# Whole-number FFN weights in float32r against a two-part input, in a 16-sequence transformer kernel

### What does this kernel compute?

```python
SCALE = 1.0 / 127.0
wg, wu, wd = (w.astype(x.dtype) * SCALE for w in (w_gate, w_up, w_down))   # 384x128, 384x128, 128x384
gate = jnp.einsum('bsd,hd->bsh', x, wg)
up = jnp.einsum('bsd,hd->bsh', x, wu)
h = jax.nn.silu(gate) * up
return jnp.einsum('bsh,dh->bsd', h, wd)

x = x + L0_attention(xn) + L0_mla_and_moe(xn)
xn = layernorm(x)
x = x + L1_attention(xn) + L1_ffn(xn)
```

### Which lines change?

The weights of gate and up are kept as whole numbers in float32r. x1T is split: ScalarE copies it rounded to float32r, GpSimd subtracts that from x1T and writes the rest in float32r. Each projection is two full-width matmuls, one per part, into the same bank. The factor 1/127 goes into the scale of the tanh, and the two others into the down weights.

```diff
-        wgu = sb("wgu", [P, 2 * FF1])
+        wgu = sb("wgu", [P, 2 * FF1], F32R)
+        x1_parts = sb("x1_parts", [P, 2, SEQ], F32R)
...
             def ff_up(b, c):            # tensor
+                if c == 0:
+                    pe.wait_ge(sig["x1_rest"], total(b, "x1_rest"))
                 for j in range(2):
-                    dense(misc_bank(b, "ff_gate" if j == 0 else "ff_hid", c + 1), P,
-                          wgu[:, FF1 * j + P * c:FF1 * j + P * c + P], x1T[:], "ff_ps")
+                    m = misc_bank(b, "ff_gate" if j == 0 else "ff_hid", c + 1)
+                    weights = wgu[:, FF1 * j + P * c:FF1 * j + P * c + P]
+                    pe.matmul(m[:], weights, x1_parts[:, 0, :], start=True, stop=False)
+                    pe.matmul(m[:], weights, x1_parts[:, 1, :], start=False, stop=True).then_inc(sig["ff_ps"], 1)
...
-                    v.tensor_scalar(wgu[:], wi[:, 0:2 * FF1], 1.0 / 127.0, None, ALU.mult).then_inc(setup_dve, 1)
-                    v.tensor_scalar(wd[:].rearrange("p c d -> p (c d)"), wi[:, 2 * FF1:3 * FF1], 1.0 / 127.0, 0.5,
+                    v.tensor_scalar(wgu[:], wi[:, 0:2 * FF1], 1.0, None, ALU.mult).then_inc(setup_dve, 1)
+                    v.tensor_scalar(wd[:].rearrange("p c d -> p (c d)"), wi[:, 2 * FF1:3 * FF1], 1.0 / 127.0, 0.5 / 127.0 ** 2,
                                     ALU.mult, ALU.mult).then_inc(setup_dve, 1)
...
             def turn(b, what):          # scalar
-                for reader in {"xn": ("a_ps",), "x1": ("b_ps", "ff_ps"),
+                for reader in {"xn": ("a_ps",), "x1": ("b_ps", "ff_ps", "x1_rest"),
...
+                if what == "x1":
+                    act.wait_ge(sig["x1_T"], total(b, "x1_T"))
+                    act.activation(x1_parts[:, 0, :], x1T[:], ACT.Copy).then_inc(sig["x1_first"], 1)
...
-                act.activation(th, misc[SPARE["ff_gate", c + 1]][:], ACT.Tanh, scale=0.5) \
+                act.activation(th, misc[SPARE["ff_gate", c + 1]][:], ACT.Tanh, scale=0.5 / 127.0) \
...
+            def x1_rest(b, what):       # gpsimd, at the table's place of "turn"
+                if what == "x1":
+                    pool.wait_ge(sig["x1_first"], total(b, "x1_first"))
+                    if not b.first:
+                        pool.wait_ge(sig["ff_ps"], total(b.prev, "ff_ps"))
+                    pool.tensor_tensor(x1_parts[:, 1, :], x1T[:], x1_parts[:, 0, :], ALU.subtract) \
+                        .then_inc(sig["x1_rest"], 1)
```

More of the change, by code:

```diff
@@ L29 @@
 BF16 = mybir.dt.bfloat16
+F32R = mybir.dt.float32r
 I32 = mybir.dt.int32
@@ L369, in kernel_program @@
                 ("res0_ready", 1), ("turned_xr", 1), ("turned_xn", 1), ("turned_r2", 1), ("turned_x1", 1),
-                ("xr_T", 1), ("xn_T", 1), ("r2_T", 1), ("x1_T", 1),
+                ("xr_T", 1), ("xn_T", 1), ("r2_T", 1), ("x1_T", 1), ("x1_first", 1), ("x1_rest", 1),
                 ("mq_ps", 2), ("mk_ps", 2), ("rope_dve", 4), ("mq_full", 1), ("mk_full", 1),
@@ L1422, in _ @@
                             x2_norm=x2_norm, gate=gate, scatter=scatter, gather=gather,
-                            x1_norm=x1_norm, res0_start=res0_start, res1_start=res1_start),
+                            x1_norm=x1_norm, res0_start=res0_start, res1_start=res1_start, turn=x1_rest),
                  ordered(LATE["POOL"]))
```

### Where does the old version spend its time?

The page is one execution under the profiler, slowest core; times in us unless marked ns, Lnnn a source line. Parts: engine busy times, 40 slices in busy tenths (PEclk is TensorE's granted clock), DMA queues, the critical chain, the costliest instruction groups (busy, mean ns, idle before and its releaser), DMA issues. The chain is left out here.

```text
span 2813.9 us, 121706 instructions
## 1 busy us (share of the span) xinstructions
PE 2628.6 (93%) x51440; PEld 1437.3 (51%) x51440; DVE 2305.2 (82%) x6003; ACT 1727.4 (61%) x3522; POOL 791.1 (28%) x1369
## 2 busy tenths in 40 slices
PE   5969999999999999999999999999999999999958
PEld 2435454645546465464645546464554646546432
DVE  5758879798898979889797988979889897988825
ACT  1725756666576666757666575766657566675725
POOL 4132422223241222423223242222324122242110
PEclk7979999999999999999999999999999999999987
DMA  3041221403112041221304122140312214132120
GB/s 98 7 125 36 79 76 32 125 25 108 55 59 89 26 135 30 89 73 36 113 25 123 43 77 79 31 125 25 110 52 67 81 29 133 29 90 73 34 71 6
DMA packets 168048, 191.30 MB, mean 68 GB/s; under 512 B 24614, under 2 KB 150736, under 8 KB 167504
## 3 DMA queue, kind: packets, MB, share of 16 engines
q1 hardware_dynamic: 163408, 175.12, 20.4%
q0 software_dynamic: 4096, 8.40, 1.0%
HBM read 84.18 MB, written 16.25 MB: 36 GB/s over the span
## 5 line engine op out<-in xcount | busy, mean ns | idle before, releaser
L1208 ACT ACTIVATE probs<-bank 128x512 f32<-128x512 f32 x2688 | 1463.7, 599 | 678.2 <-PE bank L615 670.6
L966 DVE TENSOR_REDUCE mx<-bank 128x1 f32<-128x512 f32 x2048 | 1281.2, 682 | 62.4 <-PE bank L615 49.3
L971 DVE CUSTOM_DVE_ANT_0 bank<-bank,mask 128x128 f32<-128x128 f32 (+3 forms) x1024 | 478.5, 517 | 109.2 <-PE bank L615 101.7
L615 PE MATMUL bank<-kp_B,qp_B 72*32 72x512 bf16 x4096 | 439.9, 390 | 18.5 <-DVE mx L966 9.2
L615 PE MATMUL bank<-qp_B,kp_B 74*32 74x512 bf16 x4096 | 413.5, 382 | 3.1 <-ACT probs L1208 1.7
L615 PE MATMUL bank<-qp_A,kp_A 74*32 74x512 bf16 x4096 | 408.5, 380 | 6.8 <-DVE mx L966 6.2
L615 PE MATMUL bank<-kp_A,qp_A 72*32 72x512 bf16 x4096 | 394.8, 381 | 12.4 <-DVE mx L966 7.5
L615 PE MATMUL bank<-kp_M,qp_M 72*32 72x128 bf16 (+3 forms) x4096 | 318.4, 311 | 32.0 <-DMA kp_M<-parts_k 23.5
L1353 POOL TENSOR_SCALAR nms<-mx 128x16 bf16<-128x16 f32 x192 | 39.5, 206 | 1087.1 <-DVE mx L971 509.6
L615 PE MATMUL bank<-qp_M,kp_M 74*32 74x128 bf16 (+3 forms) x4096 | 297.5, 302 | 20.0 <-DVE mx L966 15.2
L736 PE MATMUL pv<-probs,vv_B 128*32 128x512 f32 x2048 | 274.8, 594 | 1.2 <-ACT probs L1208 1.0
(11 more groups left out here) (167 smaller groups left out, 3286.4 us busy)
## 6 DMA issues: line engine op xcount, KB each, us to landing
wxs<-wx SPq DMA_DIRECT2D x112, 578.0 KB, 4.1
qp_M<-parts_q SPq DMA_DIRECT2D x144, 128.0 KB
kp_M<-parts_k SPq DMA_DIRECT2D x144, 128.0 KB
qp_A<-parts_q SPq DMA_DIRECT2D x144, 128.0 KB
qp_B<-parts_q SPq DMA_DIRECT2D x144, 128.0 KB
xp<-xq SPq DMA_DIRECT2D x16, 448.0 KB, 7.3
kp_A<-parts_k SPq DMA_DIRECT2D x144, 32.0 KB
xs<-x SPq DMA_DIRECT2D x16, 256.0 KB, 3.0
```

What stands on the lines that cost most here:

```text
L615: ins = pe.matmul(dst[at:at + n], lhsT[:, at:at + n], rhs, start=start, stop=stop, tile_position=(0, at))
L966: v.tensor_reduce(mx[:, g % 2, at:at + 1], s1[BANK[a, g, u]][:], AX.X, ALU.max) \
L971: v.tensor_tensor_reduce(bank[:, 0:keys], bank[:, 0:keys], mask[:, SEQ - keys:SEQ], 1.0, LOWEST, ALU.add, ALU.max, mx[:, g % 2, at:at + 1] ...
L1208: act.activation(probs[:, slot, :], s2[BANK2[a, g, u]][:], ACT.Exp).then_inc(sig[f"{a}_exp"], 1)
```

### How fast was the old version?

| | |
|---|---|
| median of 3 executions | 2818.49 us |
| lowest, highest | 2809.54, 2819.48 us |
| span of the profiled execution | 2813.9 us |
| TensorE matmul busy | 2628.6 us, 93% |
| TensorE weight load busy | 1437.3 us, 51% |
| VectorE busy | 2305.2 us, 82% |
| ScalarE busy | 1727.4 us, 61% |
| GpSimd busy | 791.1 us, 28% |

### Faster or slower?

The kernel needs nearly the same time, 0.27% less.

| | before | changed |
|---|---|---|
| median (14 runs each) | 2817.47 us | 2809.96 us |
| lowest, highest | 2806.52, 2820.72 us | 2803.70, 2813.91 us |
| span of the profiled execution | 2813.9 us | 2804.4 us |
| TensorE matmul busy | 2628.6 us | 2618.0 us |
| VectorE busy | 2305.2 us | 2303.3 us |

The ratio of changed to before is 0.9973, 95% interval 0.9965 to 0.9981: faster by 7.6 us, between 5.4 and 9.9 us. The forecast was 2790 us, 28 us faster. In what follows a ratio is turned into us with 2817 us.

The account below looks back on a forecast made before the run. The prediction took TensorE to set the pace where the change acts, with VectorE the limit afterwards. Of 41 us saved on TensorE, two thirds were kept: 2818 - 28 = 2790 us, range 2772 to 2813 us.

Parts of the forecast that it names:

- What bounds the stage: FFN gate and up projections: TensorE sets the pace, two projections of one chunk holding it 1.72 us, 0.86 us each.
- The size of the saving: Each gate or up projection costs about 0.43 us and saves 0.43 us; 41 us of TensorE over 16 sequences x 6.
- The share that is kept: Of the 41 us TensorE saving, two thirds reach the end, 28 us, since VectorE then becomes the limit.
- VectorE's 2.7 idle us: In 1250 to 1260 us, VectorE mostly waits for products, about 2.7 us per sequence, while TensorE is full.
- The extra work: Before the FFN: ScalarE copy 0.60 us, GpSimd subtraction about 1.18 us per sequence; 4.5 us remain, new wait costs little.
- The way to the slower side: Gate and up projections: float32r runs at f32 pace, a projection takes 1.72 us, time ends near 2901 us; chance 5%.
- milder miss: VectorE's order takes nearly everything back, time near 2812 us; no chance of its own, within 0.5% got 0.19.

### Why was the prediction right in direction and wrong in size?

The main cause: the change takes 29 us from TensorE, but the time fell by 7.6 us, because VectorE is the scarce engine of the stage and its waits there fell by only 0.54 us per sequence, 0.54 x 16 = 8.6 us. In each of the 16 sequences the FFN works through three chunks of 128 hidden rows: two projections on TensorE, a tanh on ScalarE, two elementwise products on VectorE; then come the down projection and its addition on VectorE. Before the change VectorE waited 1.35 us in front of these products and 1.52 us in front of the addition, in 20.48 us; after it 0.89 and 1.44 us. Its idle time outside these two waits, 20.5 us of a sequence's 166.9 us, did not change. In other kernels with the same order of steps the fall of the two waits, times 16, also goes with the fall in time, both against the kernel before: 17 and 16 us with a second buffer for the tanh in the changed kernel, 22 and 22 us with one product per projection besides, 32 and 27 us with two thirds of the changed kernel's down projection left out. Two fit badly: with one product per projection and one buffer the two waits were 6 us lower than before the change and the time 3 us longer, and with the f32 projections of the kernel before at full width the waits rose by 14 us and the time by 21 us.

- **What bounds the stage.** The forecast said that TensorE sets the pace. That was half right. Computing the f32 projections of the kernel before twice added 83 us of TensorE and 85 us of time. But leaving one of the two float32r products out of each projection of the changed kernel, 22 us less, brought nothing (2819 us against 2810 us). The kernel before stood near a bend: above it TensorE's time is paid in full, below it something else binds.
- **The size of the saving.** The step that took a projection at 0.43 us, two passes of 0.21 us, was too cheap: a chunk's two projections, four full-width float32r products between column-tiled ones, took 1.11 us, 0.555 us each. The pass itself came as forecast (0.22 to 0.23 us from start to start against 0.21 us for a bf16 score product); the two changes between full width and column tiles cost some 0.1 us each per chunk. So 29 us instead of 41 us. The Trainium skill, in "FP8 and Floating Point Precision", section "TensorE Precision Notes", says that true FP32 takes 4 passes through the array; the trace agrees, 0.86 us for an f32 projection against 0.21 us for a bf16 product of the same columns.
- **The share that is kept.** This is the step that failed most: two thirds were counted as kept, and it was a quarter (7.6 of 29 us). The forecast read VectorE's 2.7 idle us in 10 us of the stage as waits for products that quicker projections would end. Of these, 1.50 us stood in front of the down projection's addition, which the change doesn't touch, 0.72 us in front of the second chunk's products, where the wait is as long after the change, and 0.44 us in front of the third chunk's, of which 0.03 us were left. With two thirds of the changed kernel's down projection left out, it took 2786 us, 19 us less, and the wait before the addition went from 24.1 to 0.5 us in total. The rest, 1.35 us per sequence before the products, was the most that quicker projections could bring in this order of steps, 22 us.
- **The wait that the forecast left out.** Of these 22 us a third was taken, since the three chunks share one buffer for the tanh: the next tanh waits until VectorE has done both products of the chunk before, 2.13 us from tanh to tanh in the trace (0.60 + 0.69 + 0.69 us and the steps between). With f32 projections at 1.72 us a chunk this showed at the second chunk only, which started 2.13 us behind the first before the change as after it (ScalarE waited 5.4 us for the buffer in all); the third came 2.50 us behind the second. With 1.11 us it became the limit of both (35.5 us). With two buffers the changed kernel took 2800 us, ratio to before 0.9944; two buffers in the kernel before changed nothing (1.0006). With two buffers and only one product per projection VectorE's wait before the products was nil and the time 2793 us, 22 us below before: the bound just given. The Trainium skill warns of this kind of thing in "TensorEngine Tiling (Array Packing)", section "PSUM Bottleneck": tiling makes TensorE quicker, but not the copies out of PSUM (the banks that TensorE writes), which may then set the pace. Here float32r and not tiling made it quicker, and the trace shows the like: TensorE's matmuls now wait 7.2 us, and 1.3 us before, for FFN banks that VectorE has yet to read.
- **The extra work.** The forecast held the copy and the subtraction for nearly free. With them alone the kernel before measured 1.0005 (0.9994 to 1.0016), at most 4.5 us, and they end 2.8 us before the first product that needs them. Nearly free beside the 29 us saved, then; but 4.5 us would be more than half of the net gain, and the run leaves out TensorE's new wait.
- **The way to the slower side**, float32r at the pace of f32, did not happen. The "milder miss", that VectorE's order takes nearly everything back, near 2812 us, came closest to what was measured, in its cause too.
- **Where the rest of the gain went.** Part of it could be set free by order. With the chunks 0.125 instead of 0.02 units apart in the table that orders the steps (12 units are one sequence), and the down projection 0.5 instead of 0.358 units behind the first chunk, the changed kernel took 2794.6 us (ratio to the kernel before 0.9928, 0.9915 to 0.9942), while the kernel before in that order took 2812.4 us (0.9988). There float32r is worth 17 us. One such order was tried, so this is no upper bound. With the chunks apart alone, the wait only moved, from 13.0 to 2.2 us before the products and from 24.1 to 39.5 us before the down addition, and the time stayed at 2810 us; with the down projection later alone it was 2812 us, the wait before the addition fell from 1.44 to 0.79 us per sequence, and VectorE's idle time in the 12 us behind it rose from 0.58 to 1.40 us.

What stays open: part of the 11 us that the run with one product per projection and one buffer lost against the changed kernel; why f32 projections at full width cost 21 us of time for 9 us of TensorE (VectorE's two waits account for 14 us); and what float32r would take in column tiles, which no run has.

### What carries over to other kernels?

Before counting a saving on one engine as time, list the waits of the engine that is fullest in that stage, by the operation that stands behind each: as long as the order of the work stays, the change can give back only the waits that it shortens, here 22 us at most, whatever it saves on its own engine. Then ask what ends those waits next; a loop over chunks with one buffer has a period of its own (here 2.1 us), and a stage that is quicker than this period needs a second buffer or other work between the chunks. A wait that vanishes at one operation and grows at the next is moved and not saved, so compare both, and the stretch behind the stage as well, before calling it a gain.

### What did the runs show of the hardware?

- A float32r product of 128x128 weights with 512 columns starts the next one 0.22 to 0.23 us later, a quarter of the f32 projection's 0.86 us. Next to column-tiled products the step is 0.32 to 0.34 us. In f32 at full width a chunk's two projections take 1.91 us, in four column tiles 1.72 us.
- In one trace, of the changed kernel with one product per projection, the granted clock fell to half (1.2 of 2.4 GHz) for 3.4 us behind the FFN of four sequences, and VectorE lost 1.5 us in each. TensorE had waited for banks there; in the 2 us before one of these stretches it was busy for 1.26 us. That the shorter work brought the clock down isn't shown: with two buffers and the same one product no drop stood behind an FFN. Between 220 us and the last sequence four other traces have a single drop of 3.4 us each, 90 us or more behind an FFN's products, and the changed kernel's trace has none.
